# Shorter eigenvalue sweeps, laid evenly over four recurrent layers

## The diff under test

Each sweep loses four dependent steps: the shifted diagonal `WK` is kept from the sweep before, the root is put together in one step fewer, the entry of `STEPS0` is made without the sum after `QW`, and the floor of `MM` is replaced by a ceiling of its reciprocal inside the products. Other small instructions are added beside the chain of dependent steps. The pieces are dealt by a running share of room over all four layers, and of 18 sweeps beside the layers 17 stay; beside the experts there are two passes of 9 and 8 sweeps, written out one after the other.

```diff
-BESIDE_LSTM = (5, 5, 4, 4)
-BESIDE_FFN = ((2, 8),)
+BESIDE_LSTM = (5, 4, 4, 4)
+SWEEP_PIECES = 31
+BESIDE_FFN = ((1, 9), (1, 8))
...
-yield from after(lc.made(v.tensor_scalar(lrow(W3), lrow(DD), one(KAP), None, ALU.add)))
-yield from after(lc.made(v.tensor_tensor(lrow(W1, 1), lrow(W3, 1), lrow(W3, 0, m1), ALU.mult)))
+yield from after(lc.made(v.tensor_tensor(lrow(W1, 1), lrow(WK, 1), lrow(WK, 0, m1), ALU.mult)))
...
+v.tensor_scalar(one(L7), one(L7), 0.5, None, ALU.mult)
+v.tensor_tensor(lrow(V), lrow(DD), lrow(T2), ALU.mult)
...
-v.tensor_scalar(one(L9), one(L14), 0.5, None, ALU.mult)
+v.scalar_tensor_tensor(one(L9), one(L14), one(L7), one(L5), ALU.mult, ALU.add)
+v.tensor_tensor(lrow(V), lrow(V), lrow(NW), ALU.add)
...
-root = lc.made(v.scalar_tensor_tensor(one(L13), one(L13), one(L7), one(L5), ALU.mult, ALU.add))
-yield from after(root)
...
-yield from after(lc.made(v.tensor_tensor(STEPS0[:, :, 0, 0], lrow(QW), lrow(NW), ALU.add)))
+done = lc.made(v.scalar_tensor_tensor(STEPS0[:, :, 0, 0], lrow(T2), one(L13), lrow(V), ALU.mult, ALU.add))
...
-yield from after(lc.made(v.tensor_scalar(lf[:, MM, :], lf[:, MM, :], 1e-37, None, ALU.max)))
...
-yield from after(lc.made(v.tensor_tensor(lrow(GA), lrow(GA), lrow(RM), ALU.mult)))
+yield from after(lc.made(v.scalar_tensor_tensor(lrow(GA), lrow(RM), 1e37, lrow(GA), ALU.min, ALU.mult)))
...
+v.scalar_tensor_tensor(lrow(WK), lrow(DD), one(KAP), lrow(W1), ALU.add, ALU.add)
...
-def beside_lstm(pieces):
-    for _ in range(pieces):
+def room(p, t):
+    return 3 if t == 0 else 7 if p == 3 else 10
+all_room = sum(4 * plan(p)[2] * room(p, t) for p in range(1, SKIPS + 1) for t in range(p))
+rooms, laid = [0], [0]
+def beside_lstm(p, t):
+    rooms[0] += room(p, t)
+    due = SWEEP_PIECES * sum(BESIDE_LSTM) * rooms[0] // all_room
+    while laid[0] < due:
+        laid[0] += 1
         next(eigenvalues, None)
```

More of the change, by code:

```diff
@@ L245, in build @@
         SC3 = sb("SC3", [NODES, 3, 3])
-        lf = sb("lf", [NODES, 42, LEAF + 1])
+        lf = sb("lf", [NODES, 43, LEAF + 1])
         UU = sb("UU", [NODES, 2, NODES])
@@ L657, in _ @@
                 range(24)
-            (L0, L1, L2, L3, L4, L5, L6, L7, L8, L9, L10, L11, L12, L13, L14, L15, KAP, PAR) = range(24, 42)
+            (L0, L1, L2, L3, L4, L5, L6, L7, L8, L9, L10, L11, L12, L13, L14, L15, KAP, PAR, WK) = range(24, 43)
             m1 = LEAF - 1
@@ L663, in leaf_rows @@
                 v.memset(lf[:, 0:IX, :], 0.0)
-                ch(v.memset(lf[:, IX + 1:42, :], 0.0))
+                ch(v.memset(lf[:, IX + 1:43, :], 0.0))
                 v.memset(one(PAR), 1.0)
@@ L684, in leaf_rows @@
                 ch(v.tensor_tensor(lrow(B, 1), lrow(W2, 1), lrow(W2, 1), ALU.mult))
+                ch(v.tensor_scalar(lrow(WK), lrow(DD), one(KAP), None, ALU.add))
             def leaf_sweeps(lc, count):
@@ L715, in leaf_sweeps @@
                     yield from after(lc.made(v.scalar_tensor_tensor(one(L6), one(L5), one(L5), one(L4), ALU.mult, ALU.add)))
-                    v.tensor_scalar(one(L7), one(L5), 0.0, 0.5, ALU.is_ge, ALU.subtract)
-                    v.tensor_scalar(one(L8), one(L6), 2.0, None, ALU.mult)
+                    sign = lc.made(v.tensor_scalar(one(L7), one(L5), 0.0, 0.5, ALU.is_ge, ALU.subtract))
                     v.tensor_scalar(lrow(T2), lrow(ST), one(L1), one(L12), ALU.is_equal, ALU.mult)
                     yield from after(lc.made(v.tensor_scalar(one(L9).bitcast(I32), one(L6).bitcast(I32), 0.5, HALF_EXPONENT, ALU.mult, ALU.add)))
+                    lc.wait(sign)
+                    v.tensor_scalar(one(L8), one(L6), one(L7), 2.0, ALU.mult, ALU.mult)
+                    v.tensor_scalar(one(L7), one(L7), 0.5, None, ALU.mult)
                     v.tensor_scalar(lrow(T3), lrow(OHL), one(L11), None, ALU.mult)
                     v.tensor_scalar(lrow(NW), lrow(T2), -1.0, 1.0, ALU.mult, ALU.add)
+                    v.tensor_tensor(lrow(V), lrow(DD), lrow(T2), ALU.mult)
                     v.tensor_tensor(lrow(BW), lrow(B), lrow(T2), ALU.mult)
@@ L738, in leaf_sweeps @@
                     v.tensor_tensor(one(L15), lrow(DD, 0, 1), lrow(DD, 1, 2), ALU.is_lt)
-                    done = lc.made(v.scalar_tensor_tensor(lrow(QW), lrow(DD), one(L13), lrow(T2), ALU.add, ALU.mult))
+                    v.scalar_tensor_tensor(lrow(QW), lrow(DD), one(L13), lrow(T2), ALU.add, ALU.mult)
+                    done = lc.made(v.scalar_tensor_tensor(STEPS0[:, :, 0, 0], lrow(T2), one(L13), lrow(V), ALU.mult, ALU.add))
                     yield from after(done)
-                    v.tensor_tensor(one(L14), one(L14), one(L12), ALU.mult)
-                    yield from after(lc.made(v.tensor_tensor(STEPS0[:, :, 0, 0], lrow(QW), lrow(NW), ALU.add)))
-                    v.scalar_tensor_tensor(one(L14), one(L15), one(L11), one(L14), ALU.mult, ALU.add)
+                    flag = lc.made(v.tensor_tensor(one(L14), one(L14), one(L12), ALU.mult))
                     v.tensor_copy(STEPS1[:, 0:1, :, :], STEPS0[:, 0:1, :, :])
@@ L753, in leaf_sweeps @@
                         if far == 1:
+                            lc.wait(flag)
+                            v.scalar_tensor_tensor(one(L14), one(L15), one(L11), one(L14), ALU.mult, ALU.add)
+                        if far == 2:
                             v.scalar_tensor_tensor(one(L14), one(L1), 0.0, one(L14), ALU.is_equal, ALU.mult)
+                        if far == 4:
+                            v.tensor_scalar(one(L14), one(L14), -2.0, 1.0, ALU.mult, ALU.add)
                         yield from after(lc.made(v.tensor_tensor(STEPS1[:, far:, :, :], TERMS[:, 0, 0:n], TERMS[:, 1, 0:n], ALU.add)))
[L756 to L759, removed]
                     n = LEAF // 2
@@ L762, in leaf_sweeps @@
                     v.tensor_copy(lf[:, PP, 1:n + 1], STEPS1[:, 0:n, 0, 0])
+                    v.tensor_tensor(one(PAR), one(PAR), one(L14), ALU.mult)
                     yield from after(lc.made(v.tensor_tensor(lf[:, PP, n + 1:], TERMS[:, 0, 0:n, 0, 0], TERMS[:, 0, 0:n, 0, 1], ALU.add)))
@@ L769, in leaf_sweeps @@
                     yield from after(done)
-                    yield from after(lc.made(v.tensor_scalar(lf[:, MM, :], lf[:, MM, :], 1e-37, None, ALU.max)))
                     v.tensor_tensor(lrow(A1, 1), lrow(BW, 1), lrow(MM, 0, m1), ALU.mult)
                     yield from after(lc.made(v.reciprocal(lf[:, RM, :], lf[:, MM, :])))
-                    v.tensor_tensor(lrow(A1, 1), lrow(A1, 1), lrow(RM, 1), ALU.mult)
-                    v.tensor_tensor(lrow(A2, 1), lf[:, MM, 2:LEAF + 1], lrow(RM, 1), ALU.mult)
-                    yield from after(lc.made(v.tensor_tensor(lrow(GA), lrow(GA), lrow(RM), ALU.mult)))
+                    v.scalar_tensor_tensor(lrow(A1, 1), lrow(RM, 1), 1e37, lrow(A1, 1), ALU.min, ALU.mult)
+                    v.scalar_tensor_tensor(lrow(A2, 1), lrow(RM, 1), 1e37, lf[:, MM, 2:LEAF + 1], ALU.min, ALU.mult)
+                    yield from after(lc.made(v.scalar_tensor_tensor(lrow(GA), lrow(RM), 1e37, lrow(GA), ALU.min, ALU.mult)))
                     v.tensor_tensor(lrow(A1, 1), lrow(A1, 1), lrow(A2, 1), ALU.mult)
@@ L972, in _ @@
                     for t in range(p):
-                        pieces = 3 if t == 0 else 7 if p == 3 else 10
                         for u in range(2):
@@ L977, in _ @@
                             c, tc = CC[:, u, 0:cols], TC[:, u, 0:cols]
-                            beside_lstm(pieces)
+                            beside_lstm(p, t)
                             dve.wait_ge(L[p, "act"], n + 3)
```

## What the kernel has to compute

```python
for p in range(1, MAX_SKIP + 1):                       # block 1: windows of 1, 2, 3, 4 nodes
    wins = h[:, :nw * p, :].reshape(Bv * nw, p, Hd)
    last = _lstm_last(Wih[p-1], Whh[p-1], bih[p-1], bhh[p-1], wins)
    h = h.at[:, idx, :].set(last.reshape(Bv, nw, Hd))
...
idx = jnp.argmax(logits, axis=-1)                      # block 2: one of 32 small experts per token
...
L_norm = d_inv_sqrt[:, None] * L * d_inv_sqrt[None, :] # block 3
_, U = jnp.linalg.eigh(L_norm)
agg = jnp.einsum('mn,bnd->bmd', U.T, features)
```

## Where the time went without the edit

| | before |
|---|---|
| time, median of 3 | 1608.86 us (1607.86 to 1610.26) |
| the profiled execution: time, span | 1608.8 us, 1607.0 us |
| busy: TensorE (PE), DVE, ScalarE (ACT), POOL | 1297.6, 1210.9, 680.3, 378.0 us |
| share of the chain that ended last: PE, DVE | 60%, 26% |
| granted TensorE clock, mean | 0.855 |

### Its profile

One profiled execution on the slowest core, in us unless ns is written; L12 is line 12 of the kernel. 1 busy time (PEld: TensorE's weight loads), 2 busy tenths in 40 slices (PEclk: granted clock), 3 DMA queues, 4 the chain that ended last, 5 costly groups with the idle time before them and its releaser, 6 DMA issues.

```text
span 1607.0 us, 20795 instructions
## 1 busy us (share of the span) xinstructions
PE 1297.6 (81%) x4822; PEld 809.3 (50%) x4822; DVE 1210.9 (75%) x6178; ACT 680.3 (42%) x1364; POOL 378.0 (24%) x401
## 2 busy tenths in 40 slices
PE   4767666797787779898899999998888169999970
PEld 3656553333344434477333333337777148888860
DVE  7888887989899985444998887874666338888864
ACT  2333324643344434411333333323344158888860
POOL 1000000000000003122700000010777626666660
PEclk8555557999888889988899999998889579999995
DMA  9339920000000000000500000000111247778749
GB/s 346 97 134 336 334 74 0 0 0 0 1 0 0 0 1 0 0 1 0 210 1 0 1 0 0 1 2 1 50 53 54 86 132 246 246 245 246 248 155 318
DMA packets 82507, 145.55 MB, mean 91 GB/s; under 512 B 17408, under 2 KB 57504, under 8 KB 81376
## 3 DMA queue, kind: packets, MB, share of 16 engines
q1 hardware_dynamic: 73312, 125.53, 24.1%
q0 software_dynamic: 9088, 18.89, 3.3%
HBM read 76.34 MB, written 67.99 MB: 90 GB/s over the span
## 4 chain that ended last, share of the span: by engine, by line
PE 60%; DVE 26%; POOL 5%; issue 4%; ACT 4%; DMA 1%; SPq 1%; POOLq 0%; ACTq 0%; DVEq 0%
PE PS L1721 8%; PE PS L1711 7%; PE PS L1651 6%; PE PS L1658 5%; PE PS L1814 4%; PE PS L1816 4%; PE PS L1815 4%; POOL slots L534 4%; PE PS L1713 3%; PE PS L1749 2%; PE PS L1594 2%; PE PS L1759 2%; PE PS L1690 1%; DVE REC L873 1%; PE PS L1535 1%
## 5 line engine op out<-in xcount | busy, mean ns | idle before, releaser
L1651 PE MATMUL PS<-Hh,WL 128*128 x504 | 226.0, 601 | 60.7 <-ACT CX L1418 41.9
L1651 PEld LDWEIGHTS PS<-Hh,WL 128*128 128x128 f32 x504 | 105.5, 213 | 174.6 <-issue 162.3
L541 POOL DMA_INDIRECT shares_out<-NXT,SEND x156 | 159.9, 1025 | 114.8 <-DVE NXT L1324 75.5
L496 POOL TENSOR_TENSOR X<-X,Hh 128x512 f32<-128x512 f32 x16 | 26.5, 1690 | 653.0 <-DVE Hh L992 653.0
L1455 ACT ACTIVATE CX<-PS,B 128x512 f32<-128x512 f32 x128 | 87.3, 685 | 189.0 <-PE PS L1713 188.9
L534 POOL DMA_INDIRECT slots<-XROW,SLOT x128 | 123.1, 961 | 89.4 <-DVE SLOT L1241 47.0
L1721 PE MATMUL PS<-CX,W 128*128 128x512 f32 x256 | 141.9, 641 | 0.0
L1658 PE MATMUL PS<-NX,WL 128*128 128x512 f32 (+1 forms) x288 | 122.1, 571 | 22.6 <-DVE NX L992 22.5
L1341 DVE TENSOR_TENSOR HIDL<-NX,HIDH 128x512 fp32r<-128x512 f32 x156 | 109.1, 700 | 41.2 <-ACT NX L1513 37.1
L1711 PE MATMUL PS<-Hh,W 128*128 (+1 forms) x256 | 133.2, 602 | 1.2 <-ACT WL L1436 0.9
L1418 ACT ACTIVATE CX<-PS,BLS 128x512 f32<-128x512 f32 (+1 forms) x126 | 76.5, 635 | 108.2 <-PE PS L1658 56.6
(11 more groups left out here) (464 smaller groups left out, 3010.7 us busy)
## 6 DMA issues: line engine op xcount, KB each, us to landing
slots<-LG SPq DMA_DIRECT2D x30, 1188.0 KB, 15.0
W1T<-wsplit SPq DMA_DIRECT2D x39, 512.0 KB
W2T<-wsplit SPq DMA_DIRECT2D x39, 512.0 KB, 3.9
XR<-slots SPq DMA_DIRECT2D x39, 264.0 KB, 2.7
XROW<-shares_out SPq DMA_DIRECT2D x16, 512.0 KB, 7.9
X<-xT SPq DMA_DIRECT2D x4, 1024.0 KB, 10.3
W<-f1w SPq DMA_DIRECT2D x2, 2048.0 KB, 12.2
wsplit<-W1T SPq DMA_DIRECT2D x8, 512.0 KB, 2.7
```

The costliest lines, as they stand in the source:

```text
L541: g.indirect_dma_start(shares_out, bass.IndirectOffsetOnAxis(ap=SEND[:, k % SENDS, q:q + 1], axis=0), BACK[:, k % 2, q * P:(q + 1) * P], N ...
L1651: ins = mm(wide(PS[:, 4 * u + k, :], p), WIH[:, p - 1, k, :], window(p, i, u, t), start=True, stop=(t == 0))
```

## Expected

The vector engine was taken to bound layers 1 to 3: 68 us less vector work, 15 us taken back for delays, about 5 us lost in layer 4. The saving, near 48 us, gives 1560 us, range 1543 to 1576.

## Measured

The kernel now needs 1.5% less time.

The changed kernel takes 1585.01 us (median of 4, 1583.03 to 1588.17), the kernel before 1608.56 us (median of 4): a ratio of 0.9854, 95% interval 0.9835 to 0.9872. It is faster by 23.6 us, about half of what was forecast. That of the changed kernel took 1588.17 us, the slowest of its four, and spans 1586.4 us, 20.6 us less than the one of before (1607.0); the readings add up to these 20.6, not to the 23.6 of the medians.

The account below looks back on a forecast made before the run.

Parts of the forecast that it names:

- the place of the saving: Recurrent layers 1 to 3, 310 us, bounded by the vector engine: their pieces fall from 576 to 361.
- the step that failed: Layer 4, already near TensorE's pace: six pieces in each gap cost it about 5 us more.
- 68 us of vector work: Layers 1 to 3: about 220 us for 576 old pieces, less 361 new pieces at 0.42 us each.
- 15 back for delays: Layers 1 to 3: pieces ahead of a step's hidden state still delay its matmuls, so 15 us is taken back.
- the recurrence's own 90 us: Layers 1 to 3: the recurrence's 160 vector operations, 0.69 us when wide, take some 90 us, leaving about 220 for pieces.
- 0.38 and 0.42: Layers 1 to 3: us per piece, 0.38 before and 0.42 after the change.
- The pieces' own cost: New pieces hold the same instructions in fewer steps, more of them with a bisection step: taken as 0.42 us each.
- The dense experts: Beside them DVE waits 8.45 us; one more sweep, about 10 us, is roughly offset by sixteen shorter ones, so slack holds.
- The other side: Layers 1 to 3 stay at 310 us, layer 4 grows some 10, experts' slack overrun by 2: 1621 us; slower, chance 0.03.

## Afterwards

### Why the prediction was wrong

The forecast was 1560 us, 48 us faster, with 1543 to 1576 as range; measured were 1585.01 us, 23.6 faster. The direction and the place of the saving were right, its size was not. In the profiled executions, where layers can be told apart, 20.6 us were won and 27.4 are missing.

**The cause of the measured gain.** Recurrent layers 1 to 3 carry 361 pieces of the eigenvalue work in place of 576 and became 46.4 us shorter; 25.1 were lost again in layer 4. The vector engine's busy time in layers 1 to 3 fell from 281.0 to 225.4 us. TensorE then waited 26.8 us less and, at a higher granted clock (0.95 to 0.98, 0.86 to 0.92 before), was itself busy for 20.3 us less. The vector engine no longer exceeds TensorE in layers 1 and 2; in layer 3 it still does (107.06 us against 95.42). The even dealing and the lighter load are both needed: with the old dealing put back alone the kernel took 1612.02 us, and with the old sweeps, evenly dealt, 1603.94 (1608.56 before). How much of the lighter load's part comes from the four steps and how much from the sweep that moved to the experts is not shown.

**Layer 4: the step that failed.** "Layer 4 was already near TensorE's pace; six pieces in each gap cost it about 5 us more." It cost 25.1 us (107.9 to 133.0), and this is 20 of the 27 us that are missing. Two things were not in the sum, and a run shows each:

- Pieces ahead of the first tile's h make the next matmuls wait (14.0 us in the layer, 4.2 before), and after each of these waits, of 2 to 4 us, eight matmul instructions took 5.40 to 6.46 us in place of 3.60 (granted clock 0.55 to 0.59 behind one of them, 0.87 over the layer, 0.96 before). The prediction priced the matmuls at full speed. With layer 4's pieces moved behind that h, number and work the same, the layer takes 121.4 us and the kernel 1578.42. Of these 11.7 us, 8.5 are matmuls that run faster and 2.6 shorter waits: the larger price of a wait here was what followed it.
- GpSimd's adds of the recurrent result run beside the second half of layer 4. In the kernel before, no pieces were left there, and leaving out the first eight adds changed nothing (1609.12 us). Now eight small vector operations of the pieces are held for 1.27 to 1.56 us each. With those adds left out, the layer takes 122.0 us and the kernel 1578.38. The Trainium skill, page "SBUF — State Buffer", section "SBUF: two separate sides", says that VectorE and GpSimd share a pair of SBUF ports under an exclusive lock, which a vector operation with two SBUF inputs needs too when the GpSimd operation reads SBUF, and that the loser waits for the whole instruction. The trace agrees: an add takes about 1.5 us, and so do the held operations, one for each add, while a reciprocal beside them took 0.15 us.

With both at once, the pieces moved and the adds left out, the layer takes 116.0 us and the kernel 1571.75, inside the predicted range. The 8 us of the layer that are left are waits of TensorE, half of them for the last h; what holds that was not followed up.

**Layers 1 to 3: near, partly by luck.** The prediction took 68 us of vector work off, gave 15 back for delays, and so expected 53 us; measured were 46.4 (310.2 to 263.8), 6.6 of the missing 27. But the vector work fell by 56 us only (281.0 to 225.4), and 9 of that did not come back: two errors that offset each other. The prediction took the whole 310 us as vector work; the engine was busy for 281.0 of them. So a piece, with the recurrence's own 90 us taken off as in the prediction, was 0.33 us before and 0.375 after, not 0.38 and 0.42. And no term stood for TensorE's clock, through which 20.3 of the 46.4 us came.

**The pieces' own cost: right in kind, its consequence missed.** The prediction said that new pieces hold the same instructions in fewer steps and so are heavier. With the old dealing the same 304 pieces in layers 1 and 2 hold 981 vector instructions in place of 878 (the recurrence's own among them), and these layers take 7.1 us longer. Over all four layers the instructions fell by 63 only, one sweep less the additions. So a shorter chain of steps alone frees no vector time; whether it brings anything else was not tested by itself.

**The dense experts: right.** The wait of the vector engine for TensorE before the eigenvectors is 5.6 us (8.45 before), so the seventeenth sweep fits, and the part behind layer 4 takes 932.7 us (931.5 before).

**The other side.** The danger named was that layers 1 to 3 would not shrink, layer 4 would grow by some 10 us and the experts' slack would be overrun, 1621 us. The first and the last did not come about. The longer layer 4 was the true risk, and at 10 us it was still too small.

### What to carry to other kernels

Filler work on an engine should be dealt by where the recurrence can spare it: not ahead of the operation that feeds the next matmul, but ahead of one whose result is needed later (here the second tile's h, while TensorE works on the first tile's gates; tried in layer 4 alone). When filler moves to a later stage, look at what other engines do in that stage, GpSimd's SBUF operations above all, which a stage without filler hid. And when a chain of steps is shortened inside interleaved work, change the number dealt per gap with it, or the pieces just get heavier.

### What was unexpected of the hardware

- A gap of TensorE can cost nearly twice its length: 2.62 us idle were followed by eight instructions that took 5.40 us in place of 3.60, the first 4 us of them at a granted clock of 0.55 to 0.59. It is not the same for every gap of that length: without GpSimd's adds, gaps of 2.14 and 2.62 us were followed by 5.40 and 5.18 us, others of 2.73 and 2.57 us by 3.70 us. What decides it is open.
- GpSimd's adds do not only hold forms with two tensor inputs. With the long sweeps and the even dealing, two operations with one tensor input (their scalars are read from SBUF too) were held as well, as DVE's timeline of that run shows:

```profile
604.50 1.27 DVE L720 TENSOR_SCALAR lf<-lf 64x16 f32<-64x16 f32 x1
...
606.51 1.48 DVE L722 TENSOR_SCALAR lf<-lf 64x16 f32<-64x16 f32 x1
```

The Trainium skill, in the section "SBUF: two separate sides" of the page "SBUF — State Buffer", says the same of operations that run in a two-port mode; no record here shows the mode of these two. One add caught one small operation, however short: eight adds, eight held operations in either run, with other small ones running at 0.1 to 0.3 us in between.
